# Routed experts of a first mixture: token groups outside and experts inside, weights cast by GpSimd one stage earlier, sums kept in PSUM

**Trace summary.** One profiled execution on the slowest core, in us unless ns is written; L12 is line 12 of the kernel. 1 busy time (PEld: TensorE's weight loads), 2 busy tenths in 40 slices (PEclk: granted clock), 3 DMA queues, 4 the chain that ended last, 5 costly groups with the idle time before them and its releaser, 6 DMA issues. The chain is left out here.

```text
span 1583.4 us, 32514 instructions
## 1 busy us (share of the span) xinstructions
PE 1328.8 (84%) x11238; PEld 1085.7 (69%) x11238; DVE 1149.3 (73%) x2463; ACT 722.3 (46%) x1355; POOL 607.3 (38%) x384
## 2 busy tenths in 40 slices
PE   2999888968886877675888889888887899999996
PEld 2877777856766454343566666766676798999996
DVE  7999995557884469895787887887864655666566
ACT  3665664624542246554354544535433433434442
POOL 0000000135551049994676666666642360111110
PEclk9999999989996899987899999999987899999999
DMA  5242450000000213437222313122111156999985
GB/s 215 107 160 107 159 170 3 1 0 2 0 0 19 92 46 107 140 97 195 96 95 81 110 63 127 63 83 107 64 64 57 66 226 236 413 420 419 419 359 171
DMA packets 62612, 212.18 MB, mean 134 GB/s; under 512 B 13072, under 2 KB 40560, under 8 KB 47184
## 3 DMA queue, kind: packets, MB, share of 16 engines
q1 hardware_dynamic: 59136, 201.92, 34.2%
q0 software_dynamic: 3408, 9.38, 1.5%
HBM read 174.49 MB, written 36.78 MB: 133 GB/s over the span
## 5 line engine op out<-in xcount | busy, mean ns | idle before, releaser
L1791 PE MATMUL b_ps_f<-wb,b_xb 128*128 128x512 bf16 x576 | 145.8, 402 | 14.2 <-POOL b_xb L1670 12.0
L450 PE MATMUL ps_mean<-x,diag 128*128 128x256 f32 x512 | 117.9, 390 | 46.5 <-ACT diag L409 46.5
L2181 PE MATMUL g_u<-g_xg,w_b 128*128 128x128 bf16 x2574 | 151.0, 220 | 1.4 <-issue 0.8
L2181 PEld LDWEIGHTS g_u<-g_xg,w_b 128*128 128x128 bf16 x2574 | 145.3, 98 | 9.4 <-issue 8.0
L450 PEld LDWEIGHTS ps_mean<-x,diag 128*128 128x128 f32 x512 | 98.6, 195 | 65.1 <-ACT diag L409 46.1
L2284 ACT ACTIVATE g_silu<-g_u 128x256 f32<-128x256 f32 x165 | 62.9, 384 | 167.0 <-PE g_u L2181 165.0
L1389 POOL TENSOR_TENSOR h<-h,e_rnd 128x512 f32<-128x512 f32 x64 | 133.0, 2114 | 8.6 <-ACT e_rnd L1445 8.6
L1722 ACT ACTIVATE b_fT<-b_ps_t 128x512 f32<-128x512 f32 x128 | 70.0, 592 | 126.6 <-PE b_ps_t L1802 126.0
L1664 POOL TENSOR_TENSOR b_feat<-b_feat,b_frec 128x2048 f32<-128x2048 f32 x32 | 124.7, 3899 | 0.0
L2136 POOL DMA_INDIRECT expert_outputs<-g_y,g_dest x39 | 37.5, 962 | 219.6 <-DVE g_dest L2364 209.7
L2192 PE MATMUL g_d<-w_b,g_hb 128*128 128x256 bf16 x935 | 113.4, 276 | 9.4 <-DVE h L2380 7.8
(11 more groups left out here) (266 smaller groups left out, 3115.6 us busy)
## 6 DMA issues: line engine op xcount, KB each, us to landing
w_b<-expert_words SPq DMA_DIRECT2D x40, 2176.0 KB, 7.6
x<-in_x SPq DMA_DIRECT2D x16, 2048.0 KB
b_whole<-in_f_words SPq DMA_DIRECT2D x16, 1224.0 KB, 7.5
expert_words<-b_halves SPq DMA_DIRECT2D x32, 612.0 KB, 4.0
e_grow<-gates SPq DMA_DIRECT2D x8, 1024.0 KB, 4.7
g_xr<-slots SPq DMA_DIRECT2D x39, 130.0 KB, 9.7
slots<-zero SPq DMA_DIRECT2D x1, 4992.0 KB, 25.1
w_b<-expert_outputs SPq DMA_DIRECT2D x8, 512.0 KB, 7.2
```

The lines of the kernel that those rows point to most:

```text
L450: last = pe.matmul(ps_mean[a.b][:, 0:D], diag[:, a.k, k * P:(k + 1) * P], x[:, a.k, k * D:(k + 1) * D], start=(k == 0), stop=(k == BLK - 1))
L1791: last = pe.matmul(out[:, cols], xb[:, a.b, xh, c * P:(c + 1) * P], wb[:, wh, j, c, cols], start=(i == 0), stop=(i == len(parts) - 1))
L2181: last = pe.matmul(ps_u[n.b][i][:, j * SB:(j + 1) * SB], w(c0, P), x(xh, kc), start=(m == 0), stop=(m == len(parts) - 1))
```

**Old kernel.**

| what | value |
|---|---|
| median of three | 1582.01 us |
| profiled execution: its own time, its span | 1585.29 us, 1583.4 us |
| busy share of the span: PE, DVE, ACT, POOL | 84%, 73%, 46%, 38% |
| shared expert, from the first transpose (L1269) | from 522.5 us |
| routed experts, from the first cast (L1480) | from 566.7 us |
| next stage, first matmul (L1522) | 711.2 us |
| one scaling of VectorE (L1461), 128x1024 | 1.21 us |
| granted clock of TensorE, 545 to 566, 600 to 640, 640 to 660 us | 1.00, 0.91, 0.83 |

**Computes.**

```python
scores = sigmoid(xf @ gate_w.T); _, sel = top_k(scores + expert_bias, 2)
routed_in = xf[token_ids] * scores_sorted[:, None]
h = grouped_mm(routed_in.astype(bfloat16), w_up.astype(bfloat16), onehot)
h = square(relu(h.astype(bfloat16)))
routed_out = grouped_mm(h.astype(bfloat16), w_down.astype(bfloat16), onehot).astype(bfloat16)
out = combined.reshape(-1, 2, dim).sum(axis=1) + shared_out
```

**Change tried.** The loop order is turned: groups outside, experts inside. Weights of all eight experts are kept in SBUF as bf16; GpSimd casts them in the block of the shared expert, and the loads of experts 2 to 7 move there. Gates are loaded for one group and all experts (2 MB each) instead of one expert and all tokens (1 MB each). Relu, square and rounding work on wider tiles. The rounded outputs of the eight experts are summed by TensorE with an identity in two PSUM banks, and VectorE adds the sum into `h` once for each group, with the moments behind it. GpSimd has only its memset left in the experts' block. The hardware loop over units is replaced by unrolled code.

```diff
-        self.wu, self.wd = sb("wu_f", [P, 2, DC, HID0]), sb("wd_f", [P, 2, self.NH, D])
+        self.wu_f, self.wd_f = sb("wu_f", [P, 2, DC, HID0]), sb("wd_f", [P, 2, self.NH, D])
+        self.wu, self.wd = sb("wu", [P, E0, DC, HID0], BF16), sb("wd", [P, E0, self.NH, D], BF16)
+        self.ident = sb("ident", [P, P], BF16)
-        self.grow = sb("grow", [P, 2, TOK])
+        self.grow = sb("grow", [P, 2, E0, GT])
...
     def load_weights(self, sp, ins, e):
-        m, last = chunks(HID0)[-1]
-        for dst, src in ((self.wu[:, e.b, :, :], ins["f0_up"][ds(e.t * D, D), :].rearrange("(c p) n -> p c n", p=P)),
-                         (self.wd[:, e.b, 0:m, :], ins["f0_down"][ds(e.t * HID0, m * P), :].rearrange("(c p) n -> p c n", p=P)),
-                         (self.wd[0:last, e.b, m, :], ins["f0_down"][ds(e.t * HID0 + m * P, last), :])):
-            sp.dma_start(dst, src).then_inc(self.loaded[e.b], 16)
-    def load_gates(self, sp, e):
-        sp.dma_start(self.grow[:, e.b, :], self.gates[ds(e.t, 1), :].rearrange("a m -> (a m)").partition_broadcast(P)).then_inc(self.grow_loaded[e.b], 16)
+        (m, last), b = chunks(HID0)[-1], e % 2
+        wait(sp, self.cast, (e - 1) * 3)
+        for dst, src in ((self.wu_f[:, b, :, :], ins["f0_up"][e * D:(e + 1) * D, :].rearrange("(c p) n -> p c n", p=P)),
+                         (self.wd_f[:, b, 0:m, :], ins["f0_down"][e * HID0:e * HID0 + m * P, :].rearrange("(c p) n -> p c n", p=P)),
+                         (self.wd_f[0:last, b, m, :], ins["f0_down"][e * HID0 + m * P:(e + 1) * HID0, :])):
+            sp.dma_start(dst, src).then_inc(self.loaded[b], 16)
+
+    def cast_weights(self, pool, e):
+        (m, last), b = chunks(HID0)[-1], e % 2
+        pool.wait_ge(self.loaded[b], (e // 2 + 1) * 48)
+        pool.tensor_copy(out=self.wu[:, e, :, :], in_=self.wu_f[:, b, :, :]).then_inc(self.cast, 1)
+        pool.tensor_copy(out=self.wd[:, e, 0:m, :], in_=self.wd_f[:, b, 0:m, :]).then_inc(self.cast, 1)
+        pool.tensor_copy(out=self.wd[0:last, e, m, :], in_=self.wd_f[0:last, b, m, :]).then_inc(self.cast, 1)
+
+    def load_gates(self, sp, g):
+        sp.dma_start(self.grow[:, g % 2, :, :],
+                     self.gates[:, g * GT:(g + 1) * GT].partition_broadcast(P)).then_inc(self.grow_loaded[g % 2], 16)
 
...
@@ -1257,12 +1269,20 @@
         @block.sync
             sp.wait_ge(early.gT_ready, 1)
             sp.dma_start(early.gates.rearrange("e (t m) -> (e t) m", t=NT), early.gT[:, :]).then_inc(early.gates_stored, 16)
             sp.wait_ge(early.gates_stored, 16)
-            for e in range(2):
-                early.load_gates(sp, tile(e))
+            for g in range(2):
+                early.load_gates(sp, g)
+            for e in range(2, E0):
+                early.load_weights(sp, ins, e)
+
+        @block.gpsimd
+        def _(pool):
+            pool.tensor_copy(out=early.ident[:, :], in_=K.ident[:, :])
+            for e in range(E0):
+                early.cast_weights(pool, e)
...
-    NO = TPG // 2
+    NU = NG * E0
...
-        pos = sb("pos", [P, 4, GT], BF16)
+        pos = sb("pos", [P, 2, NH, GT], BF16)
         hid = sb("hid", [P, 2, NH, GT], BF16)
-        rnd = sb("rnd", [P, 4, 2 * D], BF16)
-        ps = lambda n: ctx.enter_context(nc.psum_tensor("e_" + n, [P, 512], F32))
-        ps_u = [ps(f"u{b}") for b in range(4)]
-        ps_d = [ps(f"d{b}") for b in range(4)]
-        loaded, grow_loaded = early.loaded, early.grow_loaded
+        rnd = sb("rnd", [P, 2, TPG * D], BF16)
+        ps = lambda n, m: ctx.enter_context(nc.psum_tensor("e_" + n, [P, m * 512], F32))
+        ps_u, ps_l = ps("u", 2), ps("l", 1)
+        ps_d, ps_a = ps("d", 2), ps("a", 2)
...
         def _(sp):
-            def load(e):
-                wait(sp, S["xe_ready"], (e.t - 1) * NG)
-                early.load_gates(sp, e)
-                wait(sp, S["cast"], e.t - 1)
-                early.load_weights(sp, ins, e)
-            over(sp, 2, E0, load)
+            for g in range(2, NG):
+                sp.wait_ge(S["xe_ready"], (g - 1) * E0)
+                early.load_gates(sp, g)
...
         @block.gpsimd
         def _(pool):
-            def step(n):
-                if not (isinstance(n.t, int) and n.t == 0):
-                    add(n.at(-1))
-
-            def add(n):
-                g = n.k % NG
-                for j in range(NO):
-                    q, t = n.t * NO + j, g * TPG + 2 * j
-                    pool.wait_ge(S["rnd_ready"], q + 1)
-                    wait(pool, S["added"], q - NG * NO + 1)
-                    hs = K.h[:, t * D:(t + 2) * D]
-                    pool.tensor_tensor(out=hs, in0=hs, in1=rnd[:, (n.k * NO + j) % 4, :], op=ALU.add).then_inc(S["added"], 1)
             for weights in later:
                 weights.clear(pool)
-            units(pool, step)
-            add(tile(E0 * NG - 1, 2 * NG))
 
         @block.tensor
         def _(pe):
             def up(n):
-                eb, g = n.k // NG, n.k % NG
-                if g == 0:
-                    pe.wait_ge(S["cast_up"], n.turn * 2 + eb + 1)
-                pe.wait_ge(S["xe_ready"], n.t + 1)
+                e = n % E0
+                if n < E0:
+                    pe.wait_ge(early.cast, e * 3 + 1)
+                pe.wait_ge(S["xe_ready"], n + 1)
                 for c, (m, w) in enumerate(HB):
-                    q = n.t * NH + c
-                    wait(pe, S["relu_ready"], q - 3)
+                    out = ps_l[0:w, :] if c == NH - 1 else ps_u[0:w, c * GT:(c + 1) * GT]
+                    if c != 1:
+                        wait(pe, S["relu_ready"], (n - 1) * 2 + 1 + c // 2)
                     for kc in range(DC):
-                        last = pe.matmul(ps_u[(n.k * NH + c) % 4][0:w, :], wu[:, eb, kc, m * P:m * P + w], xe[:, n.b, kc, :],
+                        last = pe.matmul(out, wu[:, e, kc, m * P:m * P + w], xe[:, n % 2, kc, :],
                                          start=(kc == 0), stop=(kc == DC - 1))
-                    last.then_inc(S["up_ps"], 1)
+                    if c:
+                        last.then_inc(S["up_ps"], 1)
 
             def down(n):
-                eb, g = n.k // NG, n.k % NG
-                if g == 0:
-                    pe.wait_ge(S["cast"], n.turn * 2 + eb + 1)
-                pe.wait_ge(S["hid_ready"], n.t * NH + NH)
-                for j in range(NO):
-                    wait(pe, S["rnd_ready"], n.t * NO + j - 3)
-                    for i in range(2):
-                        for c, (m, w) in enumerate(HB):
-                            last = pe.matmul(ps_d[(n.k * NO + j) % 4][:, i * D:(i + 1) * D],
-                                             hid[0:w, n.b, c, (2 * j + i) * P:(2 * j + i + 1) * P], wd[0:w, eb, c, :],
-                                             start=(c == 0), stop=(c == NH - 1))
-                    last.then_inc(S["down_ps"], 1)
-
-            def step(n):
-                up(n)
-                if not (isinstance(n.t, int) and n.t == 0):
-                    down(n.at(-1))
-            units(pe, step)
-            down(tile(E0 * NG - 1, 2 * NG))
+                e = n % E0
+                if n < E0:
+                    pe.wait_ge(early.cast, e * 3 + 3)
+                wait(pe, S["rnd_ready"], n)
+                pe.wait_ge(S["hid_ready"], n * 2 + 2)
+                for j in range(TPG):
+                    for c, (m, w) in enumerate(HB):
+                        last = pe.matmul(ps_d[:, j * D:(j + 1) * D], hid[0:w, n % 2, c, j * P:(j + 1) * P], wd[0:w, e, c, :],
+                                         start=(c == 0), stop=(c == NH - 1))
+                last.then_inc(S["down_ps"], 1)
+
+            def collect(n):
+                e, g = n % E0, n // E0
+                pe.wait_ge(S["rnd_ready"], n + 1)
+                if e == 0:
+                    wait(pe, S["added"], g)
+                for j in range(2):
+                    last = pe.matmul(ps_a[:, j * 512:(j + 1) * 512], early.ident[:, :], rnd[:, n % 2, j * 512:(j + 1) * 512],
+                                     start=(e == 0), stop=(e == E0 - 1))
+                last.then_inc(S["sum_ps"], 1)
+
+            for n in range(NU + 2):
+                if n < NU:
+                    up(n)
+                if n >= 2:
+                    collect(n - 2)
+                if 1 <= n <= NU:
+                    down(n - 1)
 
         @block.scalar
         def _(act):
             def relus(n):
-                for c, (m, w) in enumerate(HB):
-                    q, slot = n.t * NH + c, (n.k * NH + c) % 4
-                    act.wait_ge(S["up_ps"], q + 1)
-                    wait(act, S["hid_ready"], q - 3)
-                    act.activation(pos[0:w, slot, :], ps_u[slot][0:w, :], ACT.Relu).then_inc(S["relu_ready"], 1)
+                wait(act, S["hid_ready"], (n - 1) * 2)
+                act.wait_ge(S["up_ps"], n * 2 + 1)
```

(149 more changed lines are left out.)

**Effect.** The kernel now needs 2.4% less time.

The changed kernel took 1544.99 us (median of four, 1543.76 to 1546.2) against 1581.91 us: a ratio of 0.9764, interval 0.9747 to 0.978, 36.9 us less. The profiled execution took 1544.74 us, its span is 1543.0 us.

A forecast was written before the change was run, and what follows sets the result against it. GpSimd's 64 adds were taken to bound the routed experts (133 of 144.5 us). Without them, units 104, start 5, end 7 and loads 1.5 us make 117.5, 27 us less: 1555 us, range 1547 to 1569.

The forecast's parts named there:

- What bound the stage: Routed experts of the first mixture: GpSimd's 64 adds of 2.11 us, 133 of 144.5 us, bind it and stretch VectorE's squares.
- Length of a unit: Routed experts after the change: 3.2 us for down, one copy, collect, next down; 32 units take 104 us.
- the hand-overs: Two waits around the copy in each routed-expert unit: 0.4 us together, estimated from 0.2 us gaps of the trace.
- collect and down together: TensorE's matmuls in each routed-expert unit: 0.42 us for the two identity matmuls, 1.37 us for the second weights.
- Start and end together: Routed experts: 5 us for one scaling and first matmuls at low clock, 7 us for last copy, collect, add, moments.
- Loads and casts of the later experts finish about when the shared expert does: Work beside the shared expert: 1.5 us for this and for larger gate loads.
- The sum of these: Routed experts, from the first cast at 566.7 us to the next stage's first matmul: 117.5 us in place of 144.5.
- everything behind the stage was taken as unchanged: After the routed experts: the sum ended at the next stage's first matmul, with no term for anything later.
- The strongest way to the other side: Routed experts: granted clock stays low, a unit about 6.4 us, stage 217 us, kernel about 1655 us; doubted, slower 0.04.

**Why the prediction was wrong.**

The prediction said 1555 us, 1547 to 1569; measured were 1545.0 us, below the range. Direction and main cause were right, the amount was short. In the two profiles the routed experts' stage lost 37.1 us, which is the main cause of the gain; the shared expert ahead of it grew by 12.4 us, and the second attention, whose code is untouched, lost 14.4 us.

- **What bound the stage: right.** It said that GpSimd's 64 adds of 2.11 us bound the routed experts. With the adds left out alone, the kernel before took 1535.81 us in a single execution, against 1584.44, and the stage 93.7 in place of 144.5 us. Of these 50.8 us the change got 37.1, once the adds were taken to TensorE and PSUM. It also said that the adds stretch VectorE's squares; without them a square took 0.42 in place of 0.98 us.
- **Length of a unit: right in kind, a little long.** It said 3.2 us, set by the chain of down (the multiplication by the second weights), one wide copy, collect (the identity matmuls that sum in PSUM), down. The chain is that, at 3.06 us: the hand-overs took 0.37 us, near the forecast 0.4, but collect and down together took only 1.67 us from weight load to weight load, not 1.79. Thirty-two units took 98 in place of 104 us. Start and end together took 9.4 in place of 12 us.
- **"Loads and casts of the later experts finish about when the shared expert does": failed.** It priced this at 1.5 us, and it was 12.4 us. The gate loads, 2 MB each in rows of 2 KB, went at some 160 GB/s, where those of before, in rows of 8 KB, had moved 414 at their best, and the weights of experts 2 to 7 stood behind them. With the gate loads moved behind these weights, the shared expert's stretch went from 56.6 to 43.8 us, and the kernel to 1536.3 us. The prediction had put this down to a small term without working out a rate. Whether the row length makes the rate is not shown, as no run changes it alone.
- **The sum of these** is 119.8 us from 566.7 us to the next stage, against 117.5 forecast. That it is so close is luck: the units, the start and the end were 8.6 us too long in the forecast, and the late weights 10.9 us too short.
- **The step that made the forecast miss: everything behind the stage was taken as unchanged.** The sum ended at the next stage's first matmul, and what followed was put at no change without a reason. But the second attention, with the same code, went from 485.7 to 471.3 us; without that the kernel would have taken about 1559 us, inside the range (an estimate, 1545.0 and 14.4 added). There VectorE and GpSimd start two long instructions within 0.1 us of each other in each pass, and the second waits for the first: the order decides between 27.1 and 28.8 us. Before, VectorE lost in five odd passes from the sixth tile on, in four of them by 0.03 us or less, after a pause of 0.11 us; after, it lost in none but the very last pass. Delaying GpSimd by about 0.1 us in the kernel before gave 1574.0 us in place of 1583.6, and delaying VectorE by 0.2 us in the changed kernel gave 1565.9 us in place of 1545.0, both as this cause says. The five passes make 8.8 of the 14.4 us, and the two runs that turned the order in the kernel before brought this stage down by 9.8 and 11.1 us. Most of the rest goes with TensorE's granted clock: the second pass took 26.5 us at 0.87 before and 24.8 us at 1.00 after, and the part behind the last layer norm 92.6 us at 0.87 and 90.3 us at 0.92. No run separates this part.
- **The strongest way to the other side** was that TensorE would be granted only its low clock in the routed experts, which would have made the kernel slower. It did not come: TensorE was granted 1.00, its high level, from about 584 us to the end of the stage; only its first matmuls, for some 3 us, ran below it, after TensorE had stood idle for 14.6 us.

What stays open is why the pause of VectorE is absent in the changed kernel. With 96 instructions put ahead in the kernel before, the pause moved to an instruction 96 places earlier in the loop and the kernel took 1575.2 us, so in that kernel it belongs to a place in the instruction stream. But the same place given back to the changed kernel, by 59 instructions, did not bring it back (1544.5 us). Something else is needed too, and no run shows what; that the routed experts were a hardware loop before and are unrolled after is a candidate and was not tried alone.

**What to carry to other kernels.**

Take accumulation off GpSimd where its adds run end to end: here they cost 50.8 us, and 13.7 of that went back for a longer chain through TensorE and ScalarE. When a load changes its shape, price it by the rate that a load of that shape shows, and look what stands behind it in the queue: here moving two gate loads behind the weights was worth 8.7 us. And do not take an untouched loop as fixed: where two engines start long instructions at nearly the same moment on something they share, look up who starts first; a wait of 0.1 us on the right one was worth 9.6 us here.

**What the runs showed of the hardware.**

- VectorE's 128x2048 maximum (float32, one input) took 1.23 us alone or first, and 4.70 us when it started 0.01 us behind GpSimd's 3.62 us multiplication; behind VectorE the multiplication took 4.61 us. A square of 512 columns in bf16, whose two inputs are one tile in SBUF, took 0.42 us without GpSimd's adds beside it, and 0.98 us on average with them.
- VectorE paused for 0.11 to 0.14 us at one place of its instruction stream, once in each body of a loop that was running undisturbed. The Trainium skill, Runtime: NRT & Kernel Launch, section "Instruction fetch mechanics", describes a small buffer refilled in blocks, whose cost at a boundary is mostly hidden. That the pause stayed at its place in the stream when 96 instructions were put ahead, and so fell on an instruction 96 places earlier in the loop, fits a cost tied to such a place. No trace shows a refill at the pause: in the kernel before, no transfer of instructions is recorded from 889 to 1111 us, while the pause came in every odd pass. Why it did not return in the unrolled kernel stays open.
- A broadcast of the gates into 128 partitions moved about 160 GB/s in rows of 2 KB and 414 GB/s in rows of 8 KB, with the DMA engines fully busy both times. The rows of 2 KB moved no more (164 GB/s) where the engines were busy for a share of 0.42, so full engines alone are not what held them.
- TensorE's granted clock over 320 us of the second attention was 1.00 in the kernel without a pass of 28.8 us and 0.98 in the one with five; with VectorE delayed it was 0.93 from 860 to 1093 us.
